# Keys ahead of queries: a reordered opening of an attention and feed-forward kernel on eight cores

## The chip, the cores and the metric

The kernel runs on the 8 cores of one Trainium2 chip. Each core works alone on half of one batch element's queries (512 of 1024 rows) and reads what it needs itself. The metric is the device time of one execution in microseconds (us), set by the slowest core; smaller is better.

## The reference

For 4 batch elements, x of 1024 x 512 and a context ctx of 2048 x 512, all in 32 bit floats:

```python
x = x + attention(layernorm(x), ctx, ctx, mask)     # 16 heads of 32, softmax over 2048 keys
x = x + tanh(layernorm(x) @ weight @ aux_weight1 @ aux_weight2 + bias)
# q = Q @ W_q.T + b_q; k = ctx @ W_k.T + b_k; v = ctx @ W_v.T + b_v
# scores = q.k / sqrt(32), where(mask == 0, -inf); out = softmax(scores) @ v @ W_o.T + b_o
```

The mask leaves at most the last quarter of the 2048 keys active, so a core finds at run time which of the 16 tiles of 128 keys have an active key. It fetches only those, four at most in the usual case.

## The kernel before

Products are made with TensorE's fp32r type, and precision is kept by splitting each operand into a high part (`_hi`, a conversion, nearly always on ScalarE) and a low part (`_lo`, the remainder raw - hi, on the vector engine, DVE, or on GpSimd, called the Pool). A product of two such operands is three passes: hi x hi, hi x lo, lo x hi. One matrix product of 512 x 512 x 512 is 16 x 3 = 48 instructions of 128 x 128 by 128 x 512.

Each engine has its own program, written out by hand in order, and semaphores tie them together. The opening, up to the attention proper, is:

1. W1 x W2 (`w12`, 48 passes, line 457): two of the three feed-forward weights multiplied. Between its first passes stand the *routing* products (lines 478 to 484): from the mask, they give the row numbers `rows_i` of the active keys. Their constants (a triangle, slot numbers, row numbers, ones) are one transfer, `const`, from memory.
2. The layer norm of x on DVE (statistics line 1034, `xn` line 1043), its transposes on TensorE (line 377) and the split `xT_hi`, `xT_lo`.
3. Queries (line 509, 48 passes), banks 4 to 7 of PSUM; evacuated as `qst_hi` (`high_q`) by ScalarE and `qst_lo` by DVE.
4. Keys (line 525, 48 passes), banks 0 to 3 once W1 x W2 has left them; evacuated as `kst_hi`, `kst_lo`.
5. Values (`one_pass`, line 539, 48 passes) and W12 x W3 (line 548, 48 passes), and between them the products `nat` (line 393) whose row maxima DVE takes (line 951), in the order of the list `ORDER`. The first value pass waits until all four `wv_lo` are there.

Then come scores, exponentials, weighted sums and denominators in the order `ATTENTION`, the output projection and the feed-forward part. Query and key parts are restacked by transfers (`stack_q`, `stack_k`) into `qs` and `ks`.

SyncE (SP) issues nearly all loads, in program order, and a wait on it holds back every load behind it. The context tiles come by four indirect gathers that the Pool issues (line 809) once `rows_i` is there. In the kernel before, three remainders of w2 stand ahead of them in the Pool's order:

```python
for kc in range(1, KC):
    pool.wait_ge(w2_h, kc)
    G.tensor_tensor(w2_lo[:, kc, :], w2_raw[:, kc, :], w2_hi[:, kc, :].bitcast(F32), ALU.subtract).then_inc(w2_l, 1)
pool.wait_ge(rows_ready, 1)
gather(0, ctxT_raw)
low(wq_lo, wq_raw, wq_hi, wq_h, wq_l)
```

## Time and profile before

| | us |
|---|---|
| runs shown: median (lowest, highest) | 166.48 (164.59, 167.16) |
| the profiled execution | 164.71 |
| span of its slowest core, core 4 | 162.9 |
| spans of cores 0 to 7 | 160.4, 157.3, 159.8, 157.7, 162.9, 159.1, 158.9, 156.8 |
| busy on core 4: TensorE, DVE, ScalarE, Pool | 147.6, 106.8, 78.1, 88.8 |

The profile is of one execution, on its slowest core unless another is named. "PE" is TensorE's matmuls, "PEld" its weight loads, "ACT" ScalarE, "SPq" SyncE's queue. Successive matmuls overlap in these rows: the distance between two starts, not the duration, is what one costs. Times are counted from the start of the span.

### The profile page before, as it was taken

The numbers are of one execution on the slowest core, as the hardware profiler recorded it, in microseconds if no ns is written. First come the engines' busy times: TensorE is split into PE (matmuls) and PEld (weight loads), VectorE is DVE, ScalarE is ACT, GpSimd is POOL, SyncE is SP. The second block draws the span as 40 slices with busy tenths as digits, with TensorE's granted clock in tenths as the row PEclk, the third lists the DMA queues.
The fourth block names the chain that finished last, engine by engine and source line by source line (L and its number), as shares of the span: only waits on it lengthen the run. The fifth ranks groups of instructions, "written<-read, shape, count | busy, mean of one in ns | idle before, by whom it ended". The sixth has DMA issues, their size and how long they took to land.

```text
span 162.9 us, 2015 instructions; the slowest of 8 cores (156.8 to 162.9 us)
## 1 busy us (share of the span) xinstructions
PE 147.6 (91%) x720; PEld 99.7 (61%) x720; DVE 106.8 (66%) x211; ACT 78.1 (48%) x116; POOL 88.8 (55%) x59
## 2 busy tenths in 40 slices
PE   0699982899999999999999999999998999999991
PEld 0478661678888888788865444454432336888890
DVE  1459899925613588877868576789541608589863
ACT  3406430648572105413239796848959674011341
POOL 1044896679093003803794998979599970000081
PEclk9999998579999999999999999999999999999999
DMA  5899891008959999994306000000000002000015
GB/s 175 234 317 328 274 234 41 4 0 192 345 109 230 217 283 280 217 224 140 155 16 245 4 0 0 4 0 0 6 6 0 0 4 68 4 2 0 4 64 193
DMA packets 7472, 18.82 MB, mean 116 GB/s; under 512 B 1154, under 2 KB 1954, under 8 KB 6690
## 3 DMA queue, kind: packets, MB, share of 16 engines
q1 hardware_dynamic: 7074, 17.57, 38.4%
q0 software_dynamic: 320, 1.05, 2.4%
q8 instruction: 7, 0.11, 0.3%
q10 hardware_dynamic: 64, 0.03, 0.3%
q14 instruction: 7, 0.06, 0.1%
HBM read 11.11 MB, written 1.05 MB: 75 GB/s over the span
## 4 chain that ended last, share of the span: by engine, by line
PE 72%; DVE 12%; DMA 6%; POOL 5%; ACT 1%; issue 1%; SPq 0%; POOLq 0%
PE ps L393 10%; PE ps L509 8%; PE ps L422 7%; PE ps L539 7%; PE ps L412 7%; PE ps L548 7%; PE ps L525 7%; DMA x_sb<-in_x 6%; POOL sums L831 5%; PE ps L382 5%; PE ps L384 5%; PE ps L383 5%; DVE xn L1043 5%; PE ps L432 4%; DVE m_run L951 2%; PE ps L377 2%
## 5 line engine op out<-in xcount | busy, mean ns | idle before, releaser
L951 DVE TENSOR_REDUCE m_run<-ps 128x1 f32<-128x512 f32 x64 | 43.5, 690 | 12.2 <-PE ps L393 11.1
L831 POOL TENSOR_TENSOR sums<-prob 128x2048 f32<-128x2048 f32 x7 | 32.1, 4588 | 5.8 <-ACT prob L681 4.0
L681 ACT ACTIVATE prob<-ps 128x1024 f32<-128x1024 f32 x32 | 31.1, 1024 | 8.6 <-PE ps L412 6.8
L393 PE MATMUL ps<-ks,qs 97*128 97x512 f32 x64 | 25.7, 412 | 0.4 <-DVE m_run L951 0.2
L412 PE MATMUL ps<-qs,ks 99*128 99x512 f32 x64 | 19.9, 413 | 0.4 <-DVE m_run L951 0.3
L393 PEld LDWEIGHTS ps<-ks,qs 97*128 97x128 f32 x64 | 11.8, 187 | 9.1 <-DVE m_run L951 4.2
L422 PE MATMUL ps<-prob,vals 128*32 128x512 f32 x128 | 16.3, 599 | 0.0
L412 PEld LDWEIGHTS ps<-qs,ks 99*128 99x128 f32 x64 | 11.1, 189 | 7.1 <-ACT prob L681 3.1
L882 POOL TENSOR_TENSOR y_out<-y_out,x 128x512 f32<-128x512 f32 x3 | 3.9, 1296 | 20.7 <-ACT y_out L792 20.7
L814 POOL TENSOR_TENSOR w_lo<-w_raw,w_hi 128x512 fp32r<-128x512 f32 x4 | 5.0, 1288 | 13.6 <-ACT w_hi L653 13.6
L978 DVE STREAM_TRANSPOSE den<-ps 128x512 f32<-128x512 f32 x4 | 2.9, 717 | 12.7 <-PE ps L432 12.7
L838 POOL TENSOR_TENSOR pair_lo<-pair_raw,w_hi 128x512 fp32r<-128x512 f32 x3 | 4.5, 1511 | 11.6 <-ACT w_hi L653 11.6
L814 POOL TENSOR_TENSOR wf_lo<-wf_raw,wf_hi 128x512 fp32r<-128x512 f32 x4 | 5.1, 1287 | 7.8 <-ACT wf_hi L653 7.8
L653 ACT ACTIVATE yT_hi<-ps 128x512 fp32r<-128x512 f32 x4 | 2.4, 599 | 12.7 <-PE ps L377 12.7
L653 ACT ACTIVATE w_hi<-pair_raw 128x512 fp32r<-128x512 f32 x7 | 4.1, 624 | 8.7 <-DMA pair_raw<-in_w 8.7
L943 DVE SCALAR_TENSOR_TENSOR kst_lo<-ps,bqkv_c,kst_hi 128x512 fp32r<-128x512 f32 x4 | 3.0, 751 | 7.9 <-ACT kst_hi L659 7.9
L738 ACT ACTIVATE wf_raw<-ps 128x512 f32<-128x512 f32 x4 | 2.4, 597 | 11.6 <-PE ps L548 11.6
L422 PEld LDWEIGHTS ps<-prob,vals 128*32 128x32 f32 x128 | 3.2, 109 | 7.5 <-issue 6.9
L457 PE MATMUL ps<-w_hi,pair_lo 128*128 128x512 f32 x16 | 7.5, 467 | 0.3 <-DVE pair_lo L909 0.3
L432 PE MATMUL ps<-sums,ones 128*32 128x512 f32 x56 | 7.4, 599 | 0.4 <-POOL sums L831 0.4
L1043 DVE TENSOR_SCALAR xn<-x_sb,mv,nw 128x512 f32<-128x512 f32 x4 | 7.4, 1914 | 0.0
L814 POOL TENSOR_TENSOR wv_lo<-wv_raw,wv_hi 128x512 fp32r<-128x512 f32 x4 | 5.1, 1302 | 4.0 <-ACT wv_hi L653 4.0
(134 smaller groups left out, 333.7 us busy)
## 6 DMA issues: line engine op xcount, KB each, us to landing
pair_raw<-in_w SPq DMA_DIRECT2D x4, 512.0 KB, 8.3
qs<-qst_hi SPq DMA_DIRECT2D x8, 256.0 KB, 6.2
ks<-kst_hi SPq DMA_DIRECT2D x8, 256.0 KB, 9.6
x_sb<-in_x SPq DMA_DIRECT2D x1, 1024.0 KB, 10.0
wq_raw<-in_wq SPq DMA_DIRECT2D x2, 512.0 KB, 12.5
wk_raw<-in_wk SPq DMA_DIRECT2D x1, 1024.0 KB, 14.8
qs<-qst_lo SPq DMA_DIRECT2D x4, 256.0 KB, 6.2
wv_raw<-in_wv SPq DMA_DIRECT2D x1, 1024.0 KB, 6.0
```

The costliest lines, as they stand in the source:

```text
L393: M.matmul(ps[:, nat_bank(turn), :], qs[0:MASK_ROW + 1, h, qt * P:(qt + 1) * P], ks[0:MASK_ROW + 1, h, :], start=True, stop=True).then_inc ...
L412: ins = M.matmul(ps[:, g, :], ks[0:ROWS, h, j * P:(j + 1) * P], qs[0:ROWS, h, :], start=True, stop=True)
L422: ins = M.matmul(ps[g * DK:(g + 1) * DK, 6, :], vals[:, j, h * DK:(h + 1) * DK], prob[:, u % 4, g, :], start=j == 0, stop=j == GT - 1)
L432: ins = M.matmul(ps[g * DK:(g + 1) * DK, 7, :], ones32[:, :], tile[:, g, :], start=first, stop=last)
L509: ins = M.matmul(ps[:, 4 + m, :], left[:, kc, cols], right[:, kc, :], start=left is wq_hi and right is xT_hi and kc == 0, stop=left is wq_ ...
L525: ins = M.matmul(ps[:, m, :].rearrange("p (a c) -> p a c", c=P), left[:, kc, cols], right[:, :, kc, :], start=left is wk_hi and right is c ...
L539: ins = M.matmul(ps[:, 4 + part, :], left[:, part, kc, :], right[:, kc, :], start=first, stop=last)
L681: A.activation(prob[:, u % 4, 2 * half:2 * half + 2, :], ps[:, 2 * half:2 * half + 2, :], ACT.Exp, scale=SCALE).then_inc(exp_done, 1)
L814: G.tensor_tensor(lo[:, kc, :], raw[:, kc, :], hi[:, kc, :].bitcast(F32), ALU.subtract).then_inc(done, 1)
L831: G.tensor_tensor(sums[:, pair % 2, :, :], prob[:, u % 4, :, :], prob[:, u % 4 + 1, :, :], ALU.add).then_inc(sum_done, 1)
L951: V.tensor_reduce(dst, ps[:, nat_bank(turn), :], AX, ALU.max).then_inc(nat_done, 1)
L1043: V.tensor_scalar(xn[:, t, :], x_sb[:, t, :], mv[:, t, 0:1], nw[:, 1, t:t + 1], ALU.subtract, ALU.mult).then_inc(xn_ready, 1)
```

## The change

Eight edits, all in the opening:

- **Constants on the chip.** The `const` transfer is gone. The Pool makes `slot`, `tile_row` and `key_row` by three iotas, DVE makes the triangle `before` from two of them, and `ones` serves for the ones.
- **Constant products.** TensorE starts with nine products of `ones` with itself into bank 3 (512 columns each), and puts three more behind the first two routing products. Only two of the first four hi x hi passes of W1 x W2 stand ahead of the second pair of routing products.
- **Gathers first on the Pool.** `w2_lo` moves to DVE. Only iotas and memsets stand ahead of the gathers.
- **Order of loads on SP.** The four w12 pairs, then bqkv and ident. wk comes in two halves, which wait for gathers 0 and 1 to land; x, both halves of wq, and wv wait for gather 3.
- **Keys ahead of queries.** Keys go to banks 4 to 7, in three rounds over all four banks. The transposes of xn stand ahead of the last round's last four passes, into banks 0 to 3. Queries follow in banks 4 to 7, each bank after `kst_lo` has left it.
- **W1 x W2 out of PSUM.** ScalarE copies it to `w12_raw` as soon as it is done, and later steps read the copy.
- **Who makes the low parts.** `wk_lo` and two of the four `ctxT_lo` move to DVE. The Pool makes two `ctxT_lo`, then waits for all of `xn`, then makes `wq_lo`, `wv_lo`, `w3_lo`.
- **Stacking.** All keys are stacked first, then queries 0 and 1. w3 is loaded after the keys are stacked (`kst` now lies where w3 goes), x_late after the last query pass.

ScalarE's order is now: w1, w2, wk, ctx, the copies of W1 x W2, wq, keys 0 to 2, xT, key 3, then queries and `w12_hi` as before, then wv and w3.

```diff
@@ SP
             for kc in range(KC):
-                if kc == 2:
-                    sp.dma_start(x_sb[:, :, :], x).then_inc(x_in, 16)
                 sp.dma_start(pair_raw[:, kc, :, :], w12[kc, :, :, :]).then_inc(w12_in[kc], 16)
+            sp.dma_start(bqkv_c[:, :], bqkv).then_inc(bqkv_in, 16)
             sp.dma_start(ident[:, :], ident_in).then_inc(ident_ld, 16)
-            for half in range(2):
-                sp.dma_start(wq_raw[:, 2 * half:2 * half + 2, :], wq[:, 2 * half:2 * half + 2, :]).then_inc(wq_in[half], 16)
-            sp.dma_start(bqkv_c[:, :], bqkv).then_inc(bqkv_in, 16)
-            sp.dma_start(wk_raw[:, :, :], wk).then_inc(wk_in, 16)
+            sp.wait_ge(ctx_in[0], 16)
+            half_of(wk_raw, wk, wk_in, 0)
+            sp.wait_ge(ctx_in[1], 16)
+            half_of(wk_raw, wk, wk_in, 1)
+            sp.wait_ge(ctx_in[3], 16)
+            sp.dma_start(x_sb[:, :, :], x).then_inc(x_in, 16)
+            half_of(wq_raw, wq, wq_in, 0)
+            half_of(wq_raw, wq, wq_in, 1)
+            sp.dma_start(wv_raw[:, :, :], wv).then_inc(wv_in, 16)
...
             mask_in_rows(0)
+            for m in range(HG):
+                stack_k(0, m)
             stack_q(0)
-            sp.dma_start(wv_raw[:, :, :], wv).then_inc(wv_in, 16)
             stack_q(1)
-            stack_k(0, 0)
-            stack_q(2)
-            stack_k(0, 1)
-            sp.dma_start(w3_raw[:, :, :], w3).then_inc(w3_in, 16)
-            stack_q(3)
-            stack_k(0, 2)
-            stack_k(0, 3)
-            sp.dma_start(bo_b[:, :], bo.partition_broadcast(P)).then_inc(bo_in, 16)
             for m in range(HG):
                 sp.wait_ge(k_stacked[m], STACKED)
+            sp.dma_start(w3_raw[:, :, :], w3).then_inc(w3_in, 16)
+            stack_q(2)
+            stack_q(3)
+            sp.dma_start(bo_b[:, :], bo.partition_broadcast(P)).then_inc(bo_in, 16)
+            sp.wait_ge(q_ps, HG)
             sp.dma_start(x_late[:, :, :], x).then_inc(x_again, 16)
@@ TensorE
-            pe.wait_ge(const_ld, 16)
+            def warm(n):
+
+                for _ in range(n):
+                    M.matmul(ps[:, 3, :].rearrange("p (a c) -> p a c", c=P), ones[:, :], ones[:, :].unsqueeze(1).to_broadcast([P, 4, P]),
+                             start=True, stop=True)
+
+            pe.wait_ge(ones_set, 2)
+            warm(9)
+            pe.wait_ge(const_set, 4)
             pe.wait_ge(act_ready, 1)
...
+            warm(3)
+            w12_high(0, range(2))
             pe.wait_ge(place_ready, 1)
...
+            w12_high(0, range(2, KC))
             w12_low(0, range(KC))
...
             pe.wait_ge(rows_ready, 2)
...
+            pe.wait_ge(ctxT_h, GT)
+            for m in range(HG):
+                k_passes(wk_hi, ctxT_hi, m)
+            pe.wait_ge(ctxT_l, GT)
+            for m in range(HG):
+                k_passes(wk_hi, ctxT_lo, m)
+            for m in range(HG):
+                if m == HG - 1:
+                    pe.wait_ge(ident_ld, 16)
+                    for t in range(QT):
+                        pe.wait_ge(p12_raw, t + 1)
+                        pe.wait_ge(xn_ready, t + 1)
+                        transposes(t, lambda c: xn[:, t, c * P:(c + 1) * P]).then_inc(xT_ps, 1)
+                k_passes(wk_lo, ctxT_hi, m).then_inc(k_ps, 1)
@@ ScalarE
+            for kc in range(KC):
+                act.wait_ge(wk_in[kc // 2], 16)
+                high(wk_hi[:, kc, :], wk_raw[:, kc, :], wk_h)
+            for j in range(GT):
+                high_ctx(j)
+            for m in range(KC):
+                act.wait_ge(p12_ps, m + 1)
+                A.activation(w12_raw[:, m, :], ps[:, m, :], ACT.Copy).then_inc(p12_raw, 1)
...
             act.wait_ge(wv_in, 16)
             for kc in range(KC):
                 high(wv_hi[:, kc, :], wv_raw[:, kc, :], wv_h)
-            for m in range(HG):
-                high_k(0, m)
@@ Pool
+            G.iota(slot[:, :], [[1, NT]], base=0, channel_multiplier=0, allow_small_or_imprecise_dtypes=True).then_inc(const_set, 1)
+            G.iota(tile_row[:, :], [[0, NT]], base=0, channel_multiplier=1, allow_small_or_imprecise_dtypes=True).then_inc(const_set, 1)
+            G.iota(key_row[:, :], [[1, P]], base=0, channel_multiplier=P, allow_small_or_imprecise_dtypes=True).then_inc(const_set, 1)
             G.memset(less_rows[:, :], -1.0).then_inc(ones_set, 1)
-            for kc in range(1, KC):
-                pool.wait_ge(w2_h, kc)
-                G.tensor_tensor(w2_lo[:, kc, :], w2_raw[:, kc, :], w2_hi[:, kc, :].bitcast(F32), ALU.subtract).then_inc(w2_l, 1)
             pool.wait_ge(rows_ready, 1)
             gather(0, ctxT_raw)
-            low(wq_lo, wq_raw, wq_hi, wq_h, wq_l)
-            for j in range(GT):
+            for j in range(GT // 2):
                 pool.wait_ge(ctxT_h, j + 1)
                 G.tensor_tensor(ctxT_lo[:, j, :, :], ctxT_raw[:, j, :, :], ctxT_hi[:, j, :, :].bitcast(F32), ALU.subtract).then_inc(ctxT_l, 1)
-            low(wk_lo, wk_raw, wk_hi, wk_h, wk_l)
+            pool.wait_ge(xn_ready, QT)
+            low(wq_lo, wq_raw, wq_hi, wq_h, wq_l)
             low(wv_lo, wv_raw, wv_hi, wv_h, wv_l)
```

## Rows read from the trace of the kernel before

**Rows 1.** Spans and mean granted clock of the cores.
```profile
core 4: 162.9 us, clock 0.979
...
core 7: 156.8 us, clock 0.996
```

**Rows 2.** Chain that ended last on core 4: start, duration, what.
```profile
1.66 10.03 DMA x_sb<-in_x
11.71 2.48 DVE stat L1034 x4
...
20.18 7.34 DVE xn L1043 x4
...
29.37 13.49 PE ps L509 x48
42.87 10.88 PE ps L525 x48
```

**Rows 3.** The instructions on x_sb, core 4: ns min/median/max, first and last start.
```profile
L1043 DVE TENSOR_SCALAR xn<-x_sb,mv,nw x4: 544/652/5809, 20.1 to 21.7; 128x512 f32<-128x512 f32 x4
```

**Rows 4.** Stretches of core 4: busy (count) per engine, granted clock, DMA share, GB/s.
```profile
24.00:27.50 3.50, 0.00 (x0) 0.00 (x0) 3.50 (x2) 0.40 (x1) 3.22 (x3) 0.99 0.26 75
27.50:29.40 1.90, 1.15 (x5) 0.75 (x5) 1.86 (x5) 0.68 (x2) 0.00 (x0) 0.50 0.05 7
```

**Rows 5.** Value products, line 539, on cores 4, 6 and 7 in turn.
```profile
L539 PE MATMUL ps<-wv_hi,ctxT_hi x16: 389/395/400, 53.6 to 67.8; 128*128 128x512 f32 x16
...
L539 PE MATMUL ps<-wv_hi,ctxT_hi x16: 388/395/399, 48.5 to 63.1; 128*128 128x512 f32 x16
...
L539 PE MATMUL ps<-wv_hi,ctxT_hi x16: 388/395/400, 45.9 to 60.8; 128*128 128x512 f32 x16
```

**Rows 6.** Timeline of core 4, 0 to 28 us: start, duration, what.
```profile
0.81 0.20 POOL L834 MEMSET ones<- 128x128 f32 x1
...
5.66 0.21 PE L478 MATMUL ps<-act_t,const 16*16 16x1 f32 x2 [5.66 <-DMA const<-in_constants]
...
6.52 0.15 DVE L1017 COPY pre_sb<-ps 16x1 f32<-16x1 f32 x1 [2.01 <-PE ps L479]
...
9.49 0.17 DVE L1029 CAST rows_i<-ps 128x16 int32<-128x16 f32 x1 [0.58 <-PE ps L484]
...
10.40 0.63 PE L457 MATMUL ps<-w_hi,pair_lo 128*128 128x512 f32 x1
...
10.83 0.63 PE L457 MATMUL ps<-pair_lo,w_hi 128*128 128x512 f32 x1
...
17.41 1.10 POOL L809 DMA_INDIRECT ctxT_raw<-in_ctx,rows_i  x1 [0.16 <-issue]
...
21.32 0.94 POOL L809 DMA_INDIRECT ctxT_raw<-in_ctx,rows_i  x1 [0.30 <-issue]
...
22.19 1.47 PE L377 MATMUL ps<-ident,xn 128*128 128x128 f32 x12
```

**Rows 7.** Issue to landing: gathers (core 4, core 0), w12 pairs; 1 MB loads.
```profile
DMA to landing us min/median/max: 4.5/4.8/5.0
...
DMA to landing us min/median/max: 3.8/4.2/4.7
...
DMA to landing us min/median/max: 3.3/8.3/11.9
...
wv_raw<-in_wv SPq DMA_DIRECT2D x1, 1024.0 KB, 6.0
...
w_raw<-in_w SPq DMA_DIRECT2D x1, 1024.0 KB, 9.3
```

**Rows 8.** Evacuating the last query bank and converting wv, core 4.
```profile
42.90 0.69 ACT L667 ACTIVATE qst_hi<-ps,bqkv_c 128x512 fp32r<-128x512 f32 x1 [0.87 <-PE ps L509]
...
L653 ACT ACTIVATE wv_hi<-wv_raw x4: 614/618/632, 44.4 to 46.0; 128x512 fp32r<-128x512 f32 x4
...
L814 POOL TENSOR_TENSOR wv_lo<-wv_raw,wv_hi x4: 1298/1302/1307, 45.1 to 48.9; 128x512 fp32r<-128x512 f32 x4
```

More of the change, by code:

```diff
@@ L488, in _, with k_passes @@
                 w12_low(kc, range(KC))
-            pe.wait_ge(rows_ready, 2)
-            pe.wait_ge(ident_ld, 16)
-            for t in range(QT):
-                pe.wait_ge(xn_ready, t + 1)
-                transposes(4 + t, lambda c: xn[:, t, c * P:(c + 1) * P]).then_inc(xT_ps, 1)
+            def k_passes(left, right, m):
+                for kc in range(KC):
+                    if m == 0 and right is ctxT_hi:
+                        pe.wait_ge(wk_h if left is wk_hi else wk_l, kc + 1)
+                    ins = M.matmul(ps[:, 4 + m, :].rearrange("p (a c) -> p a c", c=P), left[:, kc, m * P:(m + 1) * P], right[:, :, kc, :],
+                                   start=left is wk_hi and right is ctxT_hi and kc == 0, stop=left is wk_lo and kc == KC - 1)
+                return ins
+            pe.wait_ge(rows_ready, 2)
+            pe.wait_ge(ctxT_h, GT)
[12 more added lines that the diff above has]
+                k_passes(wk_lo, ctxT_hi, m).then_inc(k_ps, 1)
             pe.wait_ge(xT_h, QT)
@@ L504, in _ @@
                     for kc in range(KC):
-                        if left is wq_hi and right is xT_hi and m == 0:
-                            pe.wait_ge(wq_h, kc + 1)
-                        if left is wq_lo and m == 0:
-                            pe.wait_ge(wq_l, kc + 1)
+                        if right is xT_hi and m == 0:
+                            pe.wait_ge(wq_h if left is wq_hi else wq_l, kc + 1)
                         ins = M.matmul(ps[:, 4 + m, :], left[:, kc, cols], right[:, kc, :], start=left is wq_hi and right is xT_hi and kc == 0,
@@ L511, in _ @@
                 ins.then_inc(q_ps, 1)
-            for m in range(HG):
-                cols = slice(m * P, (m + 1) * P)
-                pe.wait_ge(p12_l, m + 1)
-                for left, right in ((wk_hi, ctxT_hi), (wk_hi, ctxT_lo), (wk_lo, ctxT_hi)):
-                    if m == 0 and right is ctxT_lo:
-                        pe.wait_ge(ctxT_l, GT)
-                    for kc in range(KC):
-                        if m == 0 and left is wk_hi and right is ctxT_hi:
-                            pe.wait_ge(ctxT_h, GT)
-                            pe.wait_ge(wk_h, kc + 1)
-                        if m == 0 and left is wk_lo:
-                            pe.wait_ge(wk_l, kc + 1)
-                        ins = M.matmul(ps[:, m, :].rearrange("p (a c) -> p a c", c=P), left[:, kc, cols], right[:, :, kc, :],
-                                       start=left is wk_hi and right is ctxT_hi and kc == 0, stop=left is wk_lo and kc == KC - 1)
-                ins.then_inc(k_ps, 1)
             def one_pass(n):
@@ L543, in one_pass @@
                     if n == V_PASSES:
+                        pe.wait_ge(p12_l, KC)
                         pe.wait_ge(w3_l, KC)
-                    if first:
-                        pe.wait_ge(k_l, WF_BANK[part] + 1) if part < 2 else pe.wait_ge(v_done, WF_BANK[part] - 3)
+                    if first and part >= 2:
+                        pe.wait_ge(v_done, WF_BANK[part] - 3)
                     left, right = ((w12_hi, w3_hi), (w12_hi, w3_lo), (w12_lo, w3_hi))[which]
@@ L696, in _ @@
                 high(w1_hi[:, kc, :], w1_raw[:, kc, :], w1_h)
-                if kc:
-                    high(w2_hi[:, kc, :], w2_raw[:, kc, :], w2_h)
+                high(w2_hi[:, kc, :], w2_raw[:, kc, :], w2_h if kc else w2_first)
+            for kc in range(KC):
+                act.wait_ge(wk_in[kc // 2], 16)
[5 more added lines that the diff above has]
+                A.activation(w12_raw[:, m, :], ps[:, m, :], ACT.Copy).then_inc(p12_raw, 1)
             for kc in range(KC):
@@ L728, in _ @@
                 high(wv_hi[:, kc, :], wv_raw[:, kc, :], wv_h)
-            for m in range(HG):
-                high_k(0, m)
             act.wait_ge(w3_in, 16)
@@ L1030, in _ @@
             V.tensor_copy(mrow[:, :], ps[0:NT, 7, 0:P]).then_inc(rows_ready, 1)
-            low_w1(1)
+            for kc in range(1, KC):
+                low_w1(kc)
+                low_w2(kc)
+            for kc in range(KC):
+                low_wk(kc)
+            for j in range(GT // 2, GT):
+                low_ctx(j)
             dve.wait_ge(x_in, 16)
@@ L1044, in _ @@
                                 ALU.subtract, ALU.mult).then_inc(xn_ready, 1)
+            dve.wait_ge(bqkv_in, 16)
+            for m in range(HG - 1):
+                low_k(0, m)
             for t in range(QT):
@@ L1064, in _ @@
             low_q(3)
-            for m in range(HG):
-                low_k(0, m)
             for what, n, p in ORDER:
```

90 lines of the change are left out of this document (41 added, 49 removed).

## The prediction

> **What bounds the kernel now.** I read the spans of the cores first, then the chain of the slowest core, then the same places on the other cores. The span that counts is core 4's, 162.9 us [rows 1]; the profiled execution took 164.71 us, 1.8 us more than that span, and the median of the three runs shown is 166.48, so the profiled one is 1.1% under the median. Core 4 is not typical: core 7, the shortest, has 156.8 [rows 1]. The chain of core 4 [rows 2] shows why. x lands at 11.7, its statistics run to about 20, and then four `xn` instructions take 7.34 us together. One of the four took 5.81 us, where their median is 0.65 [rows 3]: it stood beside the Pool's four passes of `wq_lo`. TensorE had nothing to do meanwhile, and it paid twice: the granted clock went from 0.99 in the idle stretch to 0.50 behind it, the lower of the two levels, 1.2 GHz [rows 4], so that the 48 query products took 13.49 us where the 48 key products right behind them took 10.88 [rows 2]. Those 48 at the full clock are 0.227 us each, my price for every product below; a cold start costs 13.49 - 10.88 = 2.6 us.
>
> From the first value product (line 539) on TensorE runs nearly without a gap for a long time. It starts at 53.6 on core 4, at 48.5 on core 6 and at 45.9 on core 7 [rows 5]. From there to the end it is 109.3 us on core 4. On core 7 it is 156.8 - 45.9 = 110.9; there something else is waited for later. So the question for the change is one number: when does the first value product start. All that it moves lies ahead of that.
>
> **The change part by part.**
>
> (a) Routing constants made on the chip, nine constant products ahead of the routing. Now the first routing product starts at 5.66, when the constants have landed; its answer is read at 6.52, and `rows_i` is written from 9.49 to 9.66 [rows 6]. The constants' transfer no longer counts. The nine constant products start once the ones are set, at 1.0 [rows 6], and at the pace of a cold 512 column product (10.83 - 10.40 = 0.43 us between two starts, [rows 6]; 9 x 0.43 = 3.9) hold TensorE to about 4.9. From the first routing product to `rows_i` it was 9.66 - 5.66 = 4.0 with four high products in between; now there are two, and 4.9 + 4.0 less a little is 8.7, a microsecond earlier. The three iotas are not in the trace; the nearest rows are the Pool's memsets, at 0.2 us [rows 6], and from above 1.3 us, one elementwise pass of the Pool [rows 8]. At 0.2 they are hidden behind the nine products; at 1.3 each they end at 5 and cost some 1 us. I take nothing; the other end goes into the range. On cores where mask and first weights land later it is about half a microsecond later; I add 0.5 for that at the end.
>
> (b) Gathers ahead of the Pool's remainders. Now the first gather starts at 17.4, 7.9 us behind `rows_i`, because three `pair_lo` stand ahead of it [rows 6]. Those go to the vector engine, at some 0.7 us a pass. The gathers then start at 8.9, 10.2, 11.5, 12.8 (spacing (21.32 - 17.41) / 3 = 1.3). Each lands 3.8 to 5.0 us after its issue on cores 0 and 4, 4.8 in the middle on core 4 [rows 7]: the first at 13.7, the second at 15.0, the fourth at 17.6.
>
> (c) Loads behind gathers. SP now waits for the first gather before the first half of wk, for the second before the other half, and for the fourth before x, wq and wv; everything on SP behind those waits is held too. A half is 512 KB; the nearest rows are the four weight pairs of the same size, 3.3 us when alone to 11.9 in a full queue [rows 7]. The queue is nearly empty here, so I take 4.0: halves at 17.7 and 19.0.
>
> (d) ScalarE converts wk before ctx. Two `wk_hi` from 17.7, two from 19.0 to 20.2, each 0.62 by the row of `wv_hi`, then four `ctxT_hi` of the same shape [rows 8], to 22.7. TensorE needs all four before the first key product. So **keys start at 22.7**. The W1 x W2 products are done by then: the last pair lands at about 10.5 without x ahead of it, conversions and remainders take 3 us more and the last eight products 1.8, so 15 to 16. TensorE then idles 7 us. Core 4 idled through 24 to 27.5, and more, and came back at the lower clock [rows 4], so this will too.
>
> (e) Keys. 48 products from a cold start: 13.5. The xn transposes stand ahead of the last four: 16 at the 1.47 us of twelve [rows 6] are 1.9, and some 0.2 for the copies of xT. Is `xn` ready? x is issued at 17.6, lands by 24 (a 1 MB load, wv, took 6.0, [rows 7]), and from landing to the first `xn` it is 20.18 - 11.71 = 8.5 [rows 2] less the two `w1_lo` of some 0.7 that leave, 7.1 at most, so `xn` from 31.1 and, at 0.65 each with the Pool held back, complete at 33.7. The transposes' turn comes at 22.7 + 44 x 0.227 + 2.6 = 35.3. Hidden, by 1.6 us; that is also the cover that a late x would use up. The 5.81 us stall cannot come again, as `wq_lo` now waits for all of `xn`. Queries start at 22.7 + 13.5 + 1.9 + 0.2 = 38.3 and take 10.9: end at 49.2.
>
> (f) The new wait. Before, the keys stood between queries and values; ScalarE began to convert wv at 44.4, the Pool made `wv_lo` from 45.1 [rows 8], and the values came at 53.6. Now nothing stands between. ScalarE's order is still `high_q(3)`, and only then `wv_hi`; `high_q(3)` waits for the last query product. The first value product waits for all four `wv_lo`. So behind the last query product: one evacuation 0.69, one `wv_hi` 0.62, four `wv_lo` at 1.30, hand-overs 0.2: 0.69 + 0.62 + 5.2 + 0.2 = **6.7 us** in which TensorE has nothing [rows 8]. Queued behind it on TensorE: all value, W3 and maximum products; on the vector engine the maxima; on the Pool `w3_lo`. The wait again ends at the lower clock: 2.6 more.
>
> (g) Later parts. W3 is loaded behind the stacking of the keys, at about 47, and lands in 9.3 [rows 7], so at 56; its remainders take 5.2 on the Pool and are done by 62, while the 48 value products and some maxima take until 56 + 48 x 0.227 = 67 at the earliest. Hidden by 5 us. Copying P12 to SBUF, 4 x 0.6 on ScalarE, lies at 22.7 to 25 where ScalarE waits anyway. x_late, later, is hidden behind 30 us of passes.
>
> **Sum**: 22.7 + 13.5 + 1.9 + 0.2 + 10.9 + 6.7 = 55.9 for the first value product, against 53.6 on the disturbed core 4 and 45.9 and 48.5 on cores 7 and 6. Then 109.3 + 2.6, and 0.5 for a core with late first loads: a span of 168.3, and with 1.8 around it **170.1 us**, 2.2% above the median shown. Two per cent is about what a measurement can tell here.
>
> By the Trainium skill ("SBUF — State Buffer", section "Who interferes with whom") a vector instruction with two SBUF inputs contends with a GpSimd instruction that reads SBUF, and the second to start waits for the whole of the first. The trace agrees in kind: `xn` took 5.81 us beside a running Pool. This speaks against the change, which puts the vector engine's remainders beside the gathers, and it is rival 4.
>
> **The rivals.**
>
> 1. Not slower: the clock keeps its level over both waits. Place: the idle stretches ahead of keys and values. For: the rows show the level fall behind one wait only. Against: that was one of some 4 us on core 4, and these are longer. Price: 2 x 2.6, so 170.1 - 5.2 = 164.9, 1% under the median: not slower. It decides from the point where the granted clock of the first key products reads 1.00. With the short loads of rival 2 on top it is 163.2, the edge of faster by 2%.
> 2. The front is quicker, the waits cold: the gathers at 3.8 and the halves at 3.3, so keys at 21.0 instead of 22.7, and half of one cold start saved. 170.1 - 1.7 - 1.3 = 167.1, no change. For: the queue is much emptier than in the rows that I took.
> 3. The loads are late: eight cores load at once, and a half takes the median 8.3 of [rows 7] instead of 4.0, the second then lands at 23.3, and keys start 4.3 later; or x does, and eats the 1.6 of cover. 170.1 + 4.3 = 174.4, slower.
> 4. The gathers stretch: each waits for one remainder of 0.68 us (a `bn_stats` of this width, 2.48 / 4 = 0.62, is the nearest row, [rows 2]) on the vector engine, or the iotas are slow: 4 x 0.68 = 2.7 later, 172.8. For: `xn` at 5.81. Against: the gathers of 17.41 to 21.32 ran beside a `pair_lo` of the vector engine, and three spacings of 1.3 show no stretch [rows 6].
> 5. The change doesn't do what it says: the gathers stay behind something else on the Pool. Nothing is queued ahead of them but the iotas and memsets, so I give it nothing of its own.
>
> **How the numbers follow.** Forecast 170.1: 0.42, half of it on either side of the bound at 166.48 x 1.02 = 169.8. Rival 2: 0.25. Rival 3: 0.17. Rival 4: 0.08. Rival 1: 0.08, with short loads, counted as faster. So faster 0.08, within 2% 0.21 + 0.25 = 0.46, slower 0.21 + 0.17 + 0.08 = 0.46. The range leaves out rival 1 and the late end of rival 3: 164.5 to 173.5.
>
> **What the profile of the changed kernel would show.** Gathers from about 9 us; the first key product at 21 to 24 with idle time ahead of it of some 7 us and a low granted clock behind it; `xn` four times near 0.65; the first value product 6.7 us behind the last query product, released by the Pool's `wv_lo`, with a low clock behind; line 539's successor starting at 54 to 58 on all cores. I am wrong if value products follow the queries at once, if keys start before 20, or if the tail behind the first value product is much shorter than 109 us, which the forecast takes over whole.

## The result and the profile after

The changed kernel takes 176.16 us (median of 4 runs, 175.91 to 176.48) where the kernel before, beside it on the same chip, takes 166.82 (164.59 to 168.1, 4 runs). The ratio is 1.064, interval 1.053 to 1.075: slower by about 9.3 us, outside the forecast's range. In some executions the cores of one die ran at a lower granted clock; where that left no ratio, the spans of the undisturbed cores of the profiled execution are compared.

The spans and mean granted clocks of two cores after:

```profile
core 3: 168.9 us, clock 0.970
...
core 5: 174.2 us, clock 0.960
```

Before, core 4 was the outlier at 162.9 and core 7 had 156.8 [rows 1]; now six of eight cores lie between 172.9 and 174.2, so this is no stall of one core. The chain of core 5 after (start, duration, what):

```profile
1.06 4.21 PE ps L470 x9
...
9.92 6.83 DMA ctxT_raw<-in_ctx,rows_i
16.77 0.33 SPq L294
17.09 1.17 issue
18.27 7.68 DMA wk_raw<-in_wk
25.97 1.15 ACT wk_hi L652 x2
27.12 2.09 ACT ctxT_hi L652 x4
29.21 0.09 issue
29.30 12.51 PE ps L494 x44
...
45.75 10.29 PE ps L524 x44
56.06 0.69 ACT qst_hi L666
56.75 0.53 ACT wv_hi L652
57.27 0.07 issue
57.34 4.94 POOL wv_lo L814 x4
...
62.33 2.07 PE ps L538 x4
```

Up to 29 us the chain is routing, then two transfers and two conversions, one behind the other; in the chain before, TensorE's first long run began at 29.37 too [rows 2], but it was the first of two (queries, keys), and the values followed the second at 53.6 on core 4 and at 45.9 on core 7 [rows 5]. Now they start at 62.3. Between queries and values stands the new wait, 56.06 to 62.33.

The timeline of core 5 after shows why the first gather is slow (start, duration, engine, line, operation):

```profile
9.46 0.17 DVE L1040 CAST rows_i<-ps 128x16 int32<-128x16 f32 x1 [1.04 <-PE ps L483]
...
9.92 4.49 POOL L809 DMA_INDIRECT ctxT_raw<-in_ctx,rows_i  x1 [8.31 <-DVE mrow L1041]
10.35 0.67 DVE L913 TENSOR_TENSOR pair_lo<-pair_raw,w_hi 128x512 fp32r<-128x512 f32 x1
...
12.76 0.67 DVE L913 TENSOR_TENSOR pair_lo<-pair_raw,w_hi 128x512 fp32r<-128x512 f32 x1
...
14.68 0.94 POOL L809 DMA_INDIRECT ctxT_raw<-in_ctx,rows_i  x1 [0.27 <-issue]
```

The gather starts at 9.9, one microsecond behind the forecast, but its instruction lasts 4.49 us; it ends at 14.41, one microsecond behind the last of six remainders that VectorE runs without a pause. The other three gathers take 0.94 or 0.95. Before, they took 1.10 and 0.94 [rows 6]. The windows of the same core (busy and count of TensorE, its weight loads, VectorE, ScalarE, Pool; granted clock, DMA share, GB/s) show what the stall costs the queue, and the two idle stretches with the clock behind them:

```profile
12.00:14.00 2.00, 2.00 (x7) 1.52 (x6) 1.43 (x3) 0.00 (x0) 2.00 (x1) 1.00 0.00 0
...
26.00:29.30 3.30, 0.00 (x1) 0.03 (x1) 1.88 (x3) 3.30 (x7) 1.57 (x2) 0.69 0.66 231
29.30:32.00 2.70, 2.70 (x7) 2.12 (x8) 2.70 (x4) 1.84 (x4) 1.45 (x1) 0.50 0.93 235
56.00:62.30 6.30, 0.02 (x1) 0.00 (x0) 0.89 (x2) 2.76 (x5) 4.93 (x4) 0.93 1.06 229
62.30:64.00 1.70, 1.67 (x4) 1.39 (x5) 0.00 (x0) 0.00 (x0) 0.00 (x0) 0.50 1.12 281
```

From 12 to 14 us nothing at all is transferred: SP has put the loads behind gathers that the Pool can't issue. Behind each idle stretch TensorE works at 0.50, the 1.2 GHz level. Three more facts, from the rows of tiles on core 5 (ns min/median/max, first and last start): the `xn` instructions, the last W1 x W2 products, and the remainders of w3.

```profile
L1058 DVE TENSOR_SCALAR xn<-x_sb,mv,nw x4: 540/541/546, 36.5 to 37.9; 128x512 f32<-128x512 f32 x4
...
L448 PE MATMUL ps<-pair_lo,w_hi x16: 388/389/628, 10.8 to 21.7; 128*128 128x512 f32 x16
...
L814 POOL TENSOR_TENSOR w_lo<-w_raw,w_hi x4: 1280/1290/1297, 68.1 to 71.8; 128x512 fp32r<-128x512 f32 x4
```

The 5.81 us `xn` of [rows 3] is gone. W1 x W2 ends at 22.0, and the w3 remainders at 73.1: both matter below.

### The profile page after: what moved, and what is told of

Read it like the earlier page. It is cut to its first block, busy times and chain, and to the rows that moved or that the text cites. A ratio compares the mean times of both kernels' runs of the same rounds, so it can differ in the third digit from the quotient of the medians.

```text
span 174.2 us, 2047 instructions; the slowest of 8 cores (168.9 to 174.2 us)
## 1 busy us (share of the span) xinstructions
PE 154.7 (89%) x732; PEld 104.6 (60%) x732; DVE 105.9 (61%) x220; ACT 81.0 (46%) x121; POOL 81.0 (47%) x53
## 4 chain that ended last, share of the span: by engine, by line
PE 73%; DMA 8%; POOL 8%; ACT 5%; DVE 3%; issue 2%; SPq 0%; POOLq 0%
PE ps L384 9%; PE ps L538 8%; PE ps L494 7%; PE ps L524 7%; PE ps L413 6%; PE ps L403 6%; PE ps L548 6%; POOL sums L831 5%; DMA wk_raw<-in_wk 4%; PE ps L373 4%; PE ps L375 4%; PE ps L374 4%; DMA ctxT_raw<-in_ctx,rows_i 4%; PE ps L423 4%; PE ps L470 3%; POOL wv_lo L814 3%
## 5 line engine op out<-in xcount | busy, mean ns | idle before, releaser
L384 PE MATMUL ps<-ks,qs 97*128 97x512 f32 x64 | 26.4, 423 | 0.4 <-DVE m_run L963 0.2
L384 PEld LDWEIGHTS ps<-ks,qs 97*128 97x128 f32 x64 | 12.3, 195 | 9.2 <-DVE m_run L963 4.2
L538 PE MATMUL ps<-wv_hi,ctxT_hi 128*128 128x512 f32 x16 | 7.4, 464 | 6.3 <-POOL wv_lo L814 6.3
L494 PE MATMUL ps<-ctxT_hi,wk_hi 128*128 128x512 f32 x16 | 6.1, 559 | 7.2 <-ACT ctxT_hi L652 7.2
L809 POOL DMA_INDIRECT ctxT_raw<-in_ctx,rows_i x4 | 7.3, 1830 | 9.1 <-DVE mrow L1041 8.3
L990 DVE STREAM_TRANSPOSE den<-ps 128x512 f32<-128x512 f32 x4 | 2.9, 717 | 12.7 <-PE ps L423 12.7
L494 PEld LDWEIGHTS ps<-ctxT_hi,wk_hi 128*128 128x128 f32 x16 | 4.5, 292 | 8.8 <-issue 7.6
L917 DVE TENSOR_TENSOR wk_lo<-wk_raw,wk_hi 128x512 fp32r<-128x512 f32 x4 | 2.6, 688 | 11.9 <-ACT wk_hi L652 11.9
L814 POOL TENSOR_TENSOR wq_lo<-wq_raw,wq_hi 128x512 fp32r<-128x512 f32 x4 | 5.0, 1292 | 7.8 <-DVE xn L1058 7.8
L652 ACT ACTIVATE wk_hi<-wk_raw 128x512 fp32r<-128x512 f32 x4 | 2.3, 621 | 13.3 <-DMA wk_raw<-in_wk 13.3
L538 PEld LDWEIGHTS ps<-wv_hi,ctxT_hi 128*128 128x128 f32 x16 | 3.6, 222 | 7.5 <-POOL wv_lo L814 6.7
```

Source lines behind the costliest of these rows:

```text
L384: M.matmul(ps[:, nat_bank(turn), :], qs[0:MASK_ROW + 1, h, qt * P:(qt + 1) * P], ks[0:MASK_ROW + 1, h, :], start=True, stop=True).then_inc ...
L494: ins = M.matmul(ps[:, 4 + m, :].rearrange("p (a c) -> p a c", c=P), left[:, kc, m * P:(m + 1) * P], right[:, :, kc, :], start=left is wk_ ...
L538: ins = M.matmul(ps[:, 4 + part, :], left[:, part, kc, :], right[:, kc, :], start=first, stop=last)
L814: G.tensor_tensor(lo[:, kc, :], raw[:, kc, :], hi[:, kc, :].bitcast(F32), ALU.subtract).then_inc(done, 1)
```

## The experiments

Thirteen kernels, one of them measured twice, in the order of the questions. Unless it says otherwise, the edit is made in the changed kernel, and "V to end" is the time from the first value product to the end of the core's span (109.3 us on core 4 before, 110.4 to 113.2 on the others).

**1. Who holds the gather back?** VectorE waits with its later remainders until the four gathers are out:

```
+            G.memset(spare[:, :], 0.0).then_inc(gathers_out, 1)   # Pool, behind gather()
...
+            dve.wait_ge(gathers_out, 1)                           # VectorE
             for kc in range(1, KC):
                 low_w1(kc)
```

> The vector engine holds its six remainders of w1 and w2 until the Pool has issued all four gathers; nothing else differs from the changed kernel. Theory A (the first gather's 4.49 us are a wait for the vector engine's two-input passes, which end 0.98 us before it does on core 5): every gather takes 0.9 to 1.2 us, the fourth is issued at about 13.7 instead of 17.1. Rival B (a first-use cost of the Pool's gather): the first still takes 2.1 to 4.5 us with the vector engine idle beside it. The total is not the point: W1 x W2 now waits for the remainders and ends at about 24, so keys start at 25 to 28 and the time is 173 to 176.

The rows of core 5 in the quiet version:

```profile
8.79 1.10 POOL L810 DMA_INDIRECT ctxT_raw<-in_ctx,rows_i  x1 [7.19 <-DVE mrow L1043]
10.16 0.95 POOL L810 DMA_INDIRECT ctxT_raw<-in_ctx,rows_i  x1 [0.27 <-issue]
...
13.69 0.69 DVE L911 TENSOR_TENSOR pair_lo<-pair_raw,w_hi 128x512 fp32r<-128x512 f32 x1 [4.99 <-POOL spare L842]
```

No gather on any core takes over 1.10 us. Spans of the six undisturbed cores: 166.0 to 170.2, mean 167.9, where the same six had 172.4 after the change: 4.5 us. The one run in which no core was disturbed took 172.65 us. Keys start at 24.1 to 25.8 on the six instead of 25.9 to 29.3, 2.7 us earlier in the mean. The other 1.8 us lie between the first key and the first query product (13.2 us in the mean instead of 15.0): W1 x W2 now runs to 23.4 to 25.4, right up to the keys, and on cores 1 to 5 the keys start at granted clock 1.00; on core 0, idle for 1.9 us ahead of them, at 0.50 and with 14.6 us. That the stall is VectorE's doing is shown.

How long it lasts is less clear: in the changed kernel the first gather took 4.48 to 4.50 us on six cores and 2.08 on cores 1 and 3, and in other versions also 3.29, 5.69 and 6.90. Core 1 had a pause of 0.24 us between remainders, core 3 had none. The values lie about 1.2 us apart, two remainders, as if the gather were let in only between some of them. In two cases it was not held at all: on core 3 of the first version of question 2 and core 6 of the second of question 3 it started within 0.01 us of the first remainder and took 1.10, where the held ones started 0.17 behind it.

The prediction cited the Trainium skill ("SBUF — State Buffer", "Who interferes with whom") for the second instruction waiting for the whole of the first; the runs agree in kind, as a remainder has two inputs in SBUF and the gather was held, but the wait was for two to ten instructions in a row and not for one. The same section reports a probe in which `tensor_tensor` did not stall a DMA; here it did. And the 5.81 us that the prediction gave as agreement is no case of that sentence, as `xn` reads only one tile of 128x512, x_sb [rows 3].

**2. Why does a half of wk take 7.4 us?** Four versions. First the halves without any wait for gathers, right behind the W1/W2 pairs:

```
+            half_of(wk_raw, wk, wk_in, 0)      # behind the four w12 pairs
+            half_of(wk_raw, wk, wk_in, 1)
...
-            sp.wait_ge(ctx_in[0], 16)
-            half_of(wk_raw, wk, wk_in, 0)
-            sp.wait_ge(ctx_in[1], 16)
-            half_of(wk_raw, wk, wk_in, 1)
```

> SP issues both halves of wk right behind the four w12 pairs, without waiting for gathers; x, wq and wv still wait for gather 3. Theory A (the keys start late because the loads are strung one behind another's landing while the queue stands empty from 10 to 14 us): wk is there by 14, the fourth gather lands earlier too as it no longer shares the queue with wk, keys start at 21 to 24 instead of 29.3, the time is 168 to 171. Rival B (the transfers are slow by themselves, whatever their order, as eight cores read at once): gathers still take about 7 us from issue to landing, keys start at 26 or later, the time is above 173.

171.29 us (170.52 to 172.09), ratio to before 1.032 [1.014, 1.050]. Keys start at 17.9 to 25.6, near 19.3 on four cores and 7.5 us earlier in the mean, so the wait for gathers does cost what keys lack. Not all comes back, the time falls by 4.9: x is now the last to land, queries start at 31.4 to 38.6, and V to end grows to as much as 115.4 (on core 0 the chain goes through 15.15 us of stacking queries). The chain of core 4:

```profile
18.55 5.03 DMA x_sb<-in_x
...
35.25 10.30 PE ps L522 x44
```

On core 6 the first gather stalled for 6.9 us, beside ten remainders without a pause, six of W1 and W2 and four of wk:

```profile
L807 POOL DMA_INDIRECT ctxT_raw<-in_ctx,rows_i x4: 944/947/6898, 10.3 to 20.0; - x4
```

With the two following versions the waits for gathers go altogether, all loads queue up, bqkv and ident move behind wq, and `ALONE` and the place of wv's conversion are those of question 3:

```
-            sp.wait_ge(ctx_in[0], 16)
...
-            sp.wait_ge(ctx_in[1], 16)
...
-            sp.wait_ge(ctx_in[3], 16)
```

> The last kernel, and SP waits for no gather: w12, wk, x, wq, small ones and wv are issued one behind another. Theory (the strung loads and the late wv are the whole of what the new order lost, beside the first gather's issue): keys start at 19 to 22 and xn is there when the transposes' turn comes, values start at 43 to 47, the time is 155 to 161, under the kernel before. Rival (x and wk in the queue hold the gathers back, for which the waits were made): gathers take 7 us or more from issue to landing, keys start at 24 or later, the time is 163 or more.

173.76 (172.66 to 176.54), ratio 1.045 [1.025, 1.065]. Gathers land 8.3 to 10.8 us after their issue (median of each core) and keys start at 24.8 to 30.2, no earlier than the 23.1 to 30.0 of the kernel that it is built on (the second of question 3): a queue full of loads holds the gathers back by as much as the waits cost.

> The last kernel, and the vector engine holds its six remainders until the Pool has issued all gathers. Theory: every gather's issue takes 0.9 to 1.2 us, but W1 x W2 ends at about 24 and now, with ctx and wk there at 19 to 20, it is what the keys wait for: 1 to 4 us slower than the last kernel. Rival (the gathers are still the last to come): keys start earlier than in the last kernel, and it is faster by 1 to 3.

The same with VectorE quiet: 170.98 (168.62 to 181.49), ratio 1.026 [0.991, 1.061], gathers issued in 1.10 us at most, landing still 9.4 to 11.8, keys at 23.9 to 27.7. So both costs are real, and they are separate.

Last, two versions of the quiet kernel that move only the halves. In one they go out together when all gathers have landed:

```
-            sp.wait_ge(ctx_in[0], 16)
-            half_of(wk_raw, wk, wk_in, 0)
-            sp.wait_ge(ctx_in[1], 16)
-            half_of(wk_raw, wk, wk_in, 1)
             sp.wait_ge(ctx_in[3], 16)
+            half_of(wk_raw, wk, wk_in, 0)
+            half_of(wk_raw, wk, wk_in, 1)
+            sp.wait_ge(wk_in[1], 16)
```

> The changed kernel with the vector engine quiet, and both halves of wk issued one right behind the other only when all four gathers have landed; x waits for both. Theory A, gathers and halves share the queue and slow each other: with no gather in flight the first half lands in 3.3 to 4.5 us and the second in 4 to 6, and the fourth gather lands within 3.5 to 4.5 of its issue, where it took about 7 beside the halves. Theory B, a half alone is as slow: it still takes 6 us or more, and two together take longer still. Keys start at about 16.5 + 5 + 3.5 = 25 by theory A, 28 or later by theory B.

Landing times (min/median/max) of gathers and then halves on core 4:

```profile
DMA to landing us min/median/max: 3.5/3.6/3.7
...
DMA to landing us min/median/max: 4.1/4.5/4.9
```

That is theory A. On all eight cores gathers land in 3.3 to 3.9 and halves in 3.8 to 5.5. In the other both go out behind the first gather (the wait for the second gather is dropped):

> The changed kernel with the vector engine quiet, both halves issued at once behind the first gather, so that the second no longer waits for the second gather. Theory A, the rate is shared whatever is in flight (2 MB at about 200 GB/s): the bytes ahead of keys are the same, so keys start where they did with the vector engine quiet, 24 to 26, the first half is no faster (6 to 7.5) and the second takes 7 to 9. Theory B, too few transfers in flight: the rate rises to some 300 GB/s, the second half lands 2 us sooner than before and keys start 1.5 to 2 us sooner, at 22.5 to 24.

Halves take 5.9 to 8.7, a gather up to 9.3. Keys start at 23.5 to 26.4, with the halves last at 24.3 to 26.9, and with the quiet kernel's own order at 23.3 to 25.8 (all eight cores). What the order does is read from the landings: on core 4, from the first gather on, the same 2.1 MB take from 8.4 to 21.1 with the halves last (second half issued at 16.2, landing 4.9 later) and from 8.8 to 20.9 with both together (fourth gather issued at 12.7, landing 8.2 later). In the quiet kernel's own order it was from 8.9 to 20.2. That is 11 to 13 us and 165 to 185 GB/s in the mean, but not a steady rate: between 10 and 20 us, windows of 2 us on core 4 show 109 to 344 GB/s. So two transfers behind the other four gain nothing, nor does one more beside them; that the bytes alone set the time is not shown. One run each: 172.81 and 172.67, no ratio. The start of the keys can't tell, as on core 4 of both versions keys no longer wait for wk at all, the chain goes from W1 x W2 straight into them (halves last):

```profile
14.79 9.12 PE ps L448 x32
23.92 0.53 issue
24.45 10.28 PE ps L494 x44
```

Quieting VectorE delays these products' own operands, and they become the bound. On six of the eight cores of the version of question 4 with both remedies, and on core 4 of this one, TensorE stands idle for it within 11 to 16 us and then works at 0.50: the cold start has moved from the keys to W1 x W2.

**3. Is the wait ahead of the values worth its length?** wv's conversion moves ahead of the queries' evacuations:

```
             high_k(0, HG - 1)
+            act.wait_ge(wv_in, 16)
+            for kc in range(KC):
+                high(wv_hi[:, kc, :], wv_raw[:, kc, :], wv_h)
...
             high_q(3), and then, where they were:
-            act.wait_ge(wv_in, 16)
-            for kc in range(KC):
-                high(wv_hi[:, kc, :], wv_raw[:, kc, :], wv_h)
```

> ScalarE converts wv right behind the last key bank instead of behind the last query bank; nothing else differs from the changed kernel. Theory (the 6.3 us between the last query product and the first value product are the chain evacuation, wv_hi, four wv_lo): the first value product follows the last query product within 0.5 us, the clock does not fall there, and the time falls by 6.3 + 2.6 = 8.9 less at most 1.5 for a W3 that is then late: 167.5 to 169. Rival (values were really waiting for the load of wv or for the stacking): the gap stays over 3 us and the time falls by less than 4.

On undisturbed cores 0, 1, 4 and 5 values start at 50.3 to 55.4 instead of 59.3 to 62.3, but V to end grows from some 112 to 115.4 to 117.6, and the spans are 172.7, 167.1, 172.9 and 166.6 against 172.9, 171.1, 172.9 and 174.2. Two of the four gain nothing, and the other two owe most to the keys, which start 2.7 and 4.7 us earlier there; from the first key product to the end it is 142.0 to 144.4 us, where these cores had 144.1 to 145.2. The one run in which no core was disturbed took 173.54 us, far from the 167.5 to 169 of the theory. The chain and a window of core 1 name the new wait, the stacking of the queries, ahead of the first maximum product:

```profile
45.69 10.32 DMA qs<-qst_hi
56.02 0.25 issue
56.26 0.77 PE ps L384
```

```profile
52.00:56.00 4.00, 0.00 (x0) 0.00 (x0) 0.00 (x0) 0.00 (x0) 0.00 (x0) 0.89 1.06 224
```

All five engines are idle for 4 us, and the DMA engines are full at 224 GB/s. So 24 passes are let go ahead of the first maximum product (`ALONE = 24` for 3, with the edit above):

> The early conversion of wv, as before, and 24 value passes instead of 3 ahead of the first maximum product. Behind the wait for wv stood a second one in the last run: the first maximum product waited until 56.3 on core 1 for the restacked queries, whose transfer took 10.3 us. Theory: that wait now lies beside value passes, so TensorE has no gap of over 1 us between queries and values nor behind the third value pass, the clock stays at 1.00, and from the first value product to the end it is 109 to 111 us on undisturbed cores instead of 115.4 to 117.6; such cores have spans 5 to 7 us shorter than the changed kernel's at the same start of the keys. Rival (the vector engine, whose maxima start later, is the bound of this stretch): from the first value product on it stays over 113 us.

173.88 (172.96 to 175.26), ratio 1.054 [1.038, 1.070], and V to end is 114.8 to 118.3, not 109 to 111. The wait for the queries shrinks to 0.8 us or less on seven cores and the next comes into sight: w3, whose load follows the stacking of the keys. TensorE stands idle for 2.7 to 4.4 us ahead of the first W3 product on all eight cores, and on core 4 the clock is at 0.50 behind it. The chain of core 4 in that version:

```profile
46.90 9.57 DMA ks<-kst_lo
...
56.55 10.96 DMA w_raw<-in_w
67.54 0.64 ACT w_hi L652
...
68.24 4.95 POOL w_lo L814 x4
...
73.33 0.77 PE ps L548
...
80.94 0.69 DVE m_run L963
...
81.64 0.69 DVE m_run L963
```

From 80.9 to 92.9 that chain runs through 17 row maxima of VectorE, one behind the other, so the rival of the expectation holds as well: `ALONE = 24` starts the maxima later (at 61.0 on core 4), and VectorE bounds this stretch. How much of the 3 to 6 us is w3's and how much the maxima's was not separated.

To see whether this chain holds wherever the values start, the early halves of question 2 (the first edit there) were combined with it:

> The changed kernel with wk loaded without waiting for gathers, wv converted early, and 24 value passes ahead of the first maximum. Theory (behind the wait for wv stands the chain from the last key bank: its restacking, only then w3's load into the space where the key banks lie, its conversion and remainders; the end comes some 98 us behind the last w3 remainder, 171.2 - 73.3 on core 4 of the last such kernel): keys start at 19 to 22, the last w3 remainder is made at 63 to 67, 43 to 46 us behind the first key product, TensorE idles over 2 us ahead of the W3 products, and spans are 161 to 166. Rival (that chain is short of the others when the keys are early): values start at 44 to 46 and the spans are 154 to 158.

171.01 (169.45 to 181.24), ratio 1.021 [1.012, 1.031]. Values start at 44.3 to 51.4, as early as before the change or earlier, and yet spans are 162.7 to 167.9, with V to end at 115.4 to 120.5. On core 4 the stacking of the keys ends at 52.2, w3 lands at 62.5 and its remainders end at 68.2. On all eight cores TensorE waits twice, 2.1 to 5.0 us for the stacked queries and 1.8 to 4.2 us for the remainders of w3, and on cores 1, 4 and 5 the chain then runs through the maxima again. Shown: behind the wait of question 3 stand others, among them a chain through key stacking, w3's load and the Pool that the order of conversions does not shorten.

**4. What do the cold starts cost?** 32 constant products ahead of the keys and 26 ahead of the values:

```
             pe.wait_ge(rows_ready, 2)
+            warm(32, 7)
             pe.wait_ge(ctxT_h, GT)
...
                 ins.then_inc(q_ps, 1)
+            warm(26, 0)
```

> Constant products fill TensorE's two waits: 32 ahead of the keys, 26 behind the queries, about the length of the waits at the full clock. Nothing else differs from the changed kernel. Theory (each wait costs a further 2.6 us because the clock has fallen): the 48 key products and the value part run at granted clock 1.00 from their start, and the time falls by 4 to 5.2, to 171 to 172. Rival (the slow products are hidden behind the vector engine or loads): the clock reads 1.00, but the time stays within 1% of 176.2.

The two undisturbed runs took 171.08 and 171.78 us, as the theory said. In the profiled one, mean clocks are 0.98 to 1.00, V to end 109.2 to 109.5 where the change had 110.5 to 112.1, and from first key to first query product about 13.0 where core 5 had 15.2. A cold start is 2.7 us ahead of the values and 2.2 ahead of the keys. The first key products of core 0:

```profile
29.90:32.00 2.10, 2.10 (x9) 1.76 (x10) 2.10 (x3) 1.86 (x4) 1.49 (x1) 1.00 0.95 304
```

Then both remedies at once, quiet VectorE and constant products, 8 and 26 of them:

> The changed kernel with the quiet vector engine of the first experiment and constant products in both waits (8 ahead of the keys, where the wait is now short, 26 behind the queries). Theory (gather issue beside the vector engine and cold starts are separate terms that add): keys start at 24 to 26, values at 53 to 55 with the clock at 1.00, from there 109.3 to the end, spans of 162 to 165 and a time of 164 to 167, against 176.2 for the changed kernel. Rival (the chain of w3's load, hidden until now, comes into sight as the values come earlier): from the first value product to the end it is 111 or more on most cores.

168.79 (168.16 to 169.09), ratio 1.016 [1.010, 1.023]; against the change's 176.16, 7.4 us are back. Keys at 25.4 to 27.2, values at 56.3 to 58.0, V to end at 109.1 to 110.4. The tail is as forecast; the time is not (164 to 167), as keys come 1 us late and values some 31 us behind them, not 29. What is left against the kernel before is the wait ahead of the values, which constant products keep warm but do not shorten: 17.9 us or more from the first query to the first value product, against 17.8 in the changed kernel. The chain of core 1 of this version ahead of keys:

```profile
14.99 9.12 PE ps L449 x32
24.11 1.85 PE ps L471 x8
25.96 10.03 PE ps L495 x44
```

**5. What was there to gain before?** In the kernel before, one line ahead of the Pool's `wq_lo`, taken over from the change:

```
+            pool.wait_ge(xn_ready, QT)
             low(wq_lo, wq_raw, wq_hi, wq_h, wq_l)
```

> The kernel before with one line more: the Pool waits for all of xn ahead of wq_lo, as in the changed kernel. Theory (core 4's 5.81 us xn is the vector engine waiting for the Pool's wq_lo): no xn over 0.7 us on any core; wq_lo then starts at 22 instead of 22 to 23, so it costs nothing, and the slowest core comes down to 159 to 161 in undisturbed runs, the time to 161 to 163. Rival (the 5.81 has another cause): an xn over 2 us appears again in some core.

163.2 (162.73 to 164.3), ratio 0.988 [0.973, 1.003]; too near to no change, so it was repeated with five rounds:

> The kernel before with the Pool waiting for all of xn ahead of wq_lo, again, in five rounds, to tell a gain of 1 to 2% from none. Theory: 163 to 164 us, a ratio of 0.975 to 0.99 to the kernel before with the interval under 1; no xn above 0.72 us. Rival: 1.00.

162.63 (162.15 to 163.49), ratio 0.981 [0.975, 0.986]. `xn` takes 0.715 us at most. Then, with it, wv's load moved from behind the stacking of the first query part to right behind wk:

```
             sp.dma_start(wk_raw[:, :, :], wk).then_inc(wk_in, 16)
+            sp.dma_start(wv_raw[:, :, :], wv).then_inc(wv_in, 16)
...
             stack_q(0)
-            sp.dma_start(wv_raw[:, :, :], wv).then_inc(wv_in, 16)
```

> The same, and SP issues the load of wv right behind wk instead of behind the restacking of the first query part. Theory (on undisturbed cores the landing of wv, 7.2 to 9.3 us behind its issue, holds ScalarE in front of the first key evacuation and so the restacking of the keys): the first key bank is evacuated as soon as it is there, the first value and maximum products have their stacks sooner, spans fall by 1 to 2 us against the kernel without this edit. Rival (the W3 load, later in the same queue, bounds these cores anyway): no change within 0.5%.

161.04 (159.58 to 177.03), ratio 0.963 [0.956, 0.970]: faster than both kernels. Its core 4, `xn` and the remainders of wv:

```profile
L1044 DVE TENSOR_SCALAR xn<-x_sb,mv,nw x4: 533/566/707, 19.6 to 21.2; 128x512 f32<-128x512 f32 x4
```

```profile
L814 POOL TENSOR_TENSOR wv_lo<-wv_raw,wv_hi x4: 1284/1287/1292, 38.8 to 42.6; 128x512 fp32r<-128x512 f32 x4
```

wv's remainders are done at 43.9, against 50.2 before [rows 8], with the values at 47.3. On all cores values start at 47.0 to 49.0 and V to end is 109.0 to 109.6. The gathers, issued at 17 to 22, now land in some 9 us, and nothing waits for them: here the keys come second.

## Why the prediction was wrong

The forecast was 170.1, a span of 168.3; core 5 has 174.2. By its own steps, on core 5:

- **(a) routing, 8.7**: `rows_i` at 9.46, 0.8 late, of which the 0.5 for late first loads was an allowance. The iotas cost 0.13 to 0.23 us each, hidden as taken.
- **(b) gathers from 8.9, spacing 1.3, landing 4.8: failed.** The first started at 9.9 and lasted 4.49 instead of 1.1, and the second half of wk was issued at 18.3 instead of 15.0: 3.3 late, which is 1.0 for the later start and 3.4 for the stall, less 1.2 because that half went out 3.6 behind the start of the second gather and not 4.8 (rounded). My sum had nothing for VectorE beside the gathers. The mechanism is rival 4's, with its size wrong. I priced one remainder of 0.68 per gather; it was up to six ahead of one gather. My evidence against, that the gathers of 17.41 to 21.32 [rows 6] ran beside a `pair_lo`, was a single remainder; the rest of what VectorE ran beside them were instructions of 128x4 elements, 0.16 us each, and from 20.1 on the `xn` with one 128x512 input. That says nothing of six remainders in a row.
- **(c) halves in 4.0: failed.** 7.68 in the chain, 3.7 too much; rival 3 in kind. The reason that I gave for 4.0, "the queue is nearly empty here", is what the last two versions of question 2 refute: the halves share it with gathers. Without them they take 3.8 to 5.5, my figure. I priced overlapping transfers as if each were alone.
- **(d) conversions**: 3.3 from landing to the first key product, 3.7 forecast. 3.3 + 3.7 - 0.4 = 6.6, and keys start at 29.3 instead of 22.7. This is the whole miss.
- **(d) W1 x W2 done by 15 to 16: failed, hidden.** I counted when operands came and not TensorE's own work. There are 48 products; at 0.227 they are 10.9 us, from 7.5 on not over before 18.4, and about the first quarter of them came 0.43 apart. It ended at 22.0. The idle time of 7 us came out (7.3 measured) by luck, because both of its ends were 6.5 late. Had keys been ready at 22.7, TensorE would have waited 0.7 us and not 7, and that cold start need not have come. In the version of question 4 with both remedies W1 x W2 ends at 24.1 and is the bound.
- **(e) keys and queries**: 15.2 from first key to first query (15.6 forecast), 11.5 for the queries (10.9). `xn` near 0.54, four times, and ready at 38.4 ahead of its turn. Right.
- **(f) the new wait, 6.7**: 6.3, released by the Pool's `wv_lo`, clock 0.50 behind it. Right in place and size, and the 2.6 for the clock is 2.7 by question 4. As an account of what is lost there it is incomplete: question 3 takes the wait away, and most or all of it comes back later.
- **(g) w3's remainders done by 62, "hidden by 5 us": failed, still hidden.** They end at 73.1: the load was issued at 57.8, not 47, of which 6.6 are the late keys and the rest is the slow stacking of the keys. The W3 products came behind them only because the values started late as well.
- **The tail** of 109.3 + 2.6 = 111.9: 111.9. Right; with constant products it is 109.2.

The forecast sum plus 6.6 (keys), -0.4 (keys to queries), +0.6 (queries), -0.4 (wait), less the 0.5 that is no term of its own any more, gives 168.3 + 5.9 = 174.2. So the two steps that failed and count are the gathers' issue, held by VectorE (4.49 us for the first, where the sum has 1.1), and the halves of wk beside gathers (7.68 us, where it has 4.0). Rivals 3 and 4 were each in the list with 174.4 and 172.8, and with 0.17 and 0.08; they were no alternatives but came together, and I had no case for both, which with my prices would have been 170.1 + 4.3 + 2.7 = 177.1. Rival 1 (the clock keeps its level) was wrong, and so was rival 2.

**What is open.** Why four gathers and two halves move only 165 to 185 GB/s in the mean was not settled. It isn't the mix as such: with the halves free (question 2, first version) core 4 moved 353 GB/s from 14 to 16 us, gathers among them; nor does one more half in flight cure it, as the last version of question 2 shows. What the new order of keys and queries costs by itself was not measured: no version puts the queries first again and keeps the rest. Whether a separate place for the stacked keys' source, which would let w3 load early, frees the chain of question 3 wasn't tried.

## What to carry to other kernels

Before loads are ordered behind one another, look for the time in which the queue would stand empty, and price what is in flight together as the trace shows it together; landing times of single transfers hold only where nothing else is in flight. A gather that the Pool issues and many others wait for needs a pause on VectorE, not only a free Pool; look at how many two-input instructions VectorE has queued in a row. When a wait is moved off the path, look for the next two behind it before the gain is counted, and try the small parts alone: here one wait of the Pool and one earlier load gave 3.7%.

## What the runs showed of the hardware

- Back-to-back `TENSOR_TENSOR` instructions with two SBUF inputs on VectorE hold a Pool gather's issue for two to ten of them: 2.08, 3.29, 4.48, 5.69 or 6.90 us against 1.10. The one stall of 5.81 us in [rows 3] was the reverse case, VectorE behind four instructions of the Pool; it is gone when these come later (question 5).
- Copies from SBUF to SBUF that stack the queries and keys keep all DMA engines busy (share 1.06) at 224 to 232 GB/s, while loads from HBM, gathers among them, reached 353 at a share of 1.15. On the path to w3 lie 12 of them of 256 KB, 3 MB.
- The clock was at 0.50 behind both idle stretches of the changed kernel, and the cost of coming back was 2.2 to 2.7 us each time. Products with constant operands prevent it (mean clock 0.98 to 1.00). The twelve at the start warmed up TensorE for the routing on core 0 alone, where products start 0.23 us apart from 8.7 on and `rows_i` is there at 8.2; on core 5 they still started 0.43 us apart until 13.4. The row of the granted clock reads 1.00 in that stretch all the same, so early in the span the distance between starts tells the pace and the row does not.
